# Products of zeros on TensorE in the waits of a fused vision-text layer, and two pieces of a tail in another order

### Which function is being tuned?

```python
h = tok(x)                                   # patches + four shifted projections, layernorm
h = concatenate([h, txt], axis=1)            # 16 x 324 x 128
h = h + attention(layernorm(h))              # 8 heads of 16, decay 0.9
f = layernorm(h)
h = h + experts_top1(f) + gelu(f @ sw1.T) @ sw2.T
```

### What does the change do?

VectorE fills a tile `idle` with zeros. `turn_over` issues n products of it with itself, 128x128 by 128 columns, into a PSUM region that the next real work overwrites. It is called ahead of the wait for the patch weights, ahead of the waits in `tokens` and `turn_xin` for the images listed, and behind `gates` in each step from 5 on. In `turn_xin` the wait for the rows moves behind the other waits and the products. In the first group of the shared expert, product q = 1 now goes into bank 0 behind the first GELU, and q = 2 into bank 2 behind `pos_done`.

```diff
+        idle = sb("idle", [P, P])
...
-            return shared_ps[q % 2] if c == 0 else quad[:, q, :]
+            return shared_ps[q // 2 if q < 3 else 0] if c == 0 else quad[:, q, :]
...
+        TURNS_AHEAD_OF_WEIGHTS = 26
+        TURNS_AHEAD_OF_TOKENS = {0: 20, 1: 24, 2: 22}
+        TURNS_AHEAD_OF_SCORES = 3
+        TURNS_AHEAD_OF_ROWS = {0: 20, 1: 5, 15: 8}
...
+            def turn_over(into, n):
+
+                for _ in range(n):
+                    nc.tensor.matmul(into, idle[:, :], idle[:, :], start=True, stop=True)
...
+                if i in TURNS_AHEAD_OF_TOKENS:
+                    turn_over(quad[:, 1, 0:P], TURNS_AHEAD_OF_TOKENS[i])
                 pe.wait_ge(s["grid_done"], i + 1)
...
             def turn_xin(i):
 
-                pe.wait_ge(s["xin_done"], i + 1)
-
                 if i >= 4:
                     pe.wait_ge(s["nt_copied"], i - 3)
                 elif i > 0:
                     pe.wait_ge(s["xt_copied"], i)
                 if i == 3:
                     pe.wait_ge(s["mixed_s"], TILES)
+                if i in TURNS_AHEAD_OF_ROWS:
+                    turn_over(quad[:, 1, 0:P] if i < 2 else xt_ps[:, 0:P], TURNS_AHEAD_OF_ROWS[i])
+                pe.wait_ge(s["xin_done"], i + 1)
...
                 if at(5):
                     gates(n - 5)
+                    turn_over(xt_ps[:, 0:P], TURNS_AHEAD_OF_SCORES)
                 if at(3):
                     scores(n - 3, 1)
                     mix_input(n - 3, 0)
+            pe.wait_ge(s["idle_made"], 1)
+            turn_over(quad[:, 1, 0:P], TURNS_AHEAD_OF_WEIGHTS)
             pe.wait_ge(s["w_in"], 16)
...
-                elif c == 0 and q == 1:
+                elif c == 0 and q == 2:
                     pe.wait_ge(s["pos_done"], 1)
                 elif c == 0:
-                    pe.wait_ge(s["gelu_done"], q - 1)
+                    pe.wait_ge(s["gelu_done"], 1 if q == 1 else 2)
...
+            nc.vector.memset(idle[:, :], 0.0).then_inc(s["idle_made"], 1)
             nc.vector.memset(warm[:, :], 0.0).then_inc(s["warm_made"], 1)
```

More of the change, by code:

```diff
@@ L282, in build @@
         down_ps = [quad[:, 2, 0:P], quad[:, 3, 0:P]]
-        names = """const_in const_late txt_late warm_made par_in w_in qkvw_in txt_in expert_in shared_in
+        names = """const_in const_late txt_late warm_made idle_made par_in w_in qkvw_in txt_in expert_in shared_in
             pad_made pad_written rows_tail grid_init
```

### Where does the old version spend its time?

One profiled execution on the slowest core, in us unless ns is written; L12 is line 12 of the kernel. 1 busy time (PEld: TensorE's weight loads), 2 busy tenths in 40 slices (PEclk: granted clock), 3 DMA queues, 4 the chain that ended last, 5 costly groups with the idle time before them and its releaser, 6 DMA issues. The chain is left out here.

```text
span 472.2 us, 13300 instructions
## 1 busy us (share of the span) xinstructions
PE 427.0 (90%) x4174; PEld 331.8 (70%) x4175; DVE 267.7 (57%) x905; ACT 229.9 (49%) x562; POOL 292.1 (62%) x346
## 2 busy tenths in 40 slices
PE   3578899999999999998899999999999999999990
PEld 2455556666666665654446766778999999999990
DVE  1237999999999699999855551101333333333330
ACT  2445667777777477775453433243323332233320
POOL 4347656667676566676433667731777777776771
PEclk9668999999999799999779999999999999999996
DMA  8941002323333032111102329433787888888830
GB/s 299 351 142 55 20 11 76 103 78 103 103 82 101 18 98 74 52 30 52 52 16 55 107 83 297 129 87 80 233 263 239 275 249 264 252 259 246 262 102 0
DMA packets 48502, 63.76 MB, mean 135 GB/s; under 512 B 6278, under 2 KB 37512, under 8 KB 48322
## 3 DMA queue, kind: packets, MB, share of 16 engines
q1 hardware_dynamic: 43778, 54.32, 38.0%
q0 software_dynamic: 4384, 8.06, 5.5%
q10 hardware_dynamic: 288, 0.70, 0.4%
HBM read 49.11 MB, written 12.27 MB: 130 GB/s over the span
## 5 line engine op out<-in xcount | busy, mean ns | idle before, releaser
L664 POOL DMA_INDIRECT out<-work,token_buf x48 | 48.9, 1019 | 22.3 <-issue 19.8
L655 POOL DMA_INDIRECT work<-base_rows,token_buf x48 | 49.0, 1022 | 17.0 <-issue 13.5
L1532 DVE TENSOR_TENSOR work<-quad,const_sb 98x784 f32<-98x784 f32 (+1 forms) x48 | 50.5, 1052 | 7.6 <-PE quad L1083 7.4
L994 PE MATMUL bank<-x_sb,patch_w_sb 128*128 128x196 f32 x180 | 49.2, 375 | 6.1 <-DMA patch_w_sb<-in_patch_w 6.1
L1430 PE MATMUL quad<-w_sb,x_sb 128*128 x384 | 50.8, 275 | 0.0
L1413 PE MATMUL bank<-row_t,w_sb 128*128 128x128 f32 x384 | 50.8, 275 | 0.0
L607 POOL DMA_INDIRECT sorted_rows<-packed,slot_of x41 | 40.0, 976 | 16.0 <-issue 12.4
L1430 PEld LDWEIGHTS quad<-w_sb,x_sb 128*128 128x128 f32 x384 | 46.7, 192 | 0.2 <-issue 0.2
L1413 PEld LDWEIGHTS bank<-row_t,w_sb 128*128 128x128 f32 x384 | 46.7, 192 | 0.0
L952 ACT ACTIVATE row_t<-bank 128x128 f32<-128x128 f32 x48 | 13.3, 278 | 68.0 <-PE bank L1400 68.0
L1037 PE MATMUL bank<-qkv_w_sb,xin_t 128*128 128x384 f32 x96 | 43.6, 539 | 2.6 <-ACT xin_t L780 1.4
(11 more groups left out here) (154 smaller groups left out, 938.1 us busy)
## 6 DMA issues: line engine op xcount, KB each, us to landing
w_sb<-in_w SPq DMA_DIRECT2D x48, 512.0 KB
x_sb<-in_x SPq DMA_DIRECT2D x15, 588.0 KB, 4.3
token_buf<-sorted_rows SPq DMA_DIRECT2D x48, 66.0 KB
rows<-base_rows SPq DMA_DIRECT2D x10, 256.0 KB, 4.4
base_rows<-rows SPq DMA_DIRECT2D x10, 256.0 KB, 3.6
w_sb<-in_w SPq DMA_DIRECT2D x1, 2048.0 KB, 9.2
base_rows<-rows SPq DMA_DIRECT2D x16, 98.0 KB
base_rows<-rows SPq DMA_DIRECT2D x16, 64.0 KB
```

What stands on the lines that cost most here:

```text
L655: nc.gpsimd.indirect_dma_start(out=base_c[:, off % 4, :], out_offset=None, in_=base_rows, in_offset=bass.IndirectOffsetOnAxis(ap=id_of(off ...
L664: nc.gpsimd.indirect_dma_start(out=out_rows, out_offset=bass.IndirectOffsetOnAxis(ap=id_of(off), axis=0), in_=fin_c[:, off % 4, :], in_off ...
L994: mm = nc.tensor.matmul(patch_ps(i), patch_w_sb[:, k, :], x_sb[:, i % 3, k, :], start=(k == 0), stop=(k == KC - 1))
L1532: nc.vector.tensor_tensor(probs[0:w, t % 2, :, 0:w].rearrange("p (r e) n -> p r e n", e=2), score_ps(t), const("causal")[0:w, 0:w].unsquee ...
```

### How long did it take before?

| what | value |
|---|---|
| time, median of 3 runs | 479.81 us (472.6 to 480.39) |
| time of the profiled execution | 474.09 us |
| its span in the trace | 472.2 us |
| mean granted TensorE clock | 0.951 |
| TensorE busy | 427.0 us (90%) |
| VectorE busy | 267.7 us (57%) |
| ScalarE busy | 229.9 us (49%) |
| GpSimd busy | 292.1 us (62%) |

### What was predicted before the run?

The prediction took TensorE to bound the kernel nearly everywhere except at the start. Its sum was 474.1 + 3 + 2 - 2.5 - 4 = 472.6 us; it predicted 472.5 us, range 464 to 482.

### Faster or slower?

New time over old: 1.0154, so slower.

| | before | after |
|---|---|---|
| median | 476.63 us (472.6 to 480.39, 4 runs) | 481.8 us (481.02 to 482.53, 4 runs) |
| profiled execution, its span | 474.09 us, 472.2 us | 482.53 us, 480.6 us |
| second scores of the first image start | 45.96 us | 51.26 us |
| second scores of image 12 start | 206.22 us | 214.17 us |
| last counting product of the tail | 268.41 us | 276.81 us |

The kernel became slower: the ratio of the times, after to before, is 1.0154, with a 95% interval from 1.0082 to 1.0226; whether the loss exceeds 2% is open. Two of the four runs of the kernel before (480.39 and 479.81 us) fell into a slower state that the ratios here leave out, and its later medians were 473.6 us (19 runs) and 473.5 us (10 runs), so the two medians of the table understate the loss.

What follows compares the result with a forecast made beforehand.

Steps and rivals of the forecast that it cites:

- the tail: End of the kernel: reordered hidden products no longer sit 1.87 us behind the slots, the next two run at full speed; -4 us.
- the start: First images passing one after the other: surplus products of zeros against clock given back; comes out 3 us later.
- products ahead of the patch weights: Start, 26 products of zeros: said to fill a wait for a DMA, counted as nothing.
- 10 to 13 us of surplus: Start: 91 products, 24 us at 0.26 us each, against 10.4 us of wait; about 13 us too much, or 10.
- 8 us given back by the clock: Start: half the time of most products up to 48 us returns through a higher granted clock, about 8 us.
- the two prices forecast: Duration of one 128-column product: 0.26 us at full clock, perhaps nearer 0.22 us issued one behind the other without fresh weights.
- The three stretches: Start: 24 to 36 us at clock 0.64, stretching 8.83 us of work by about 3.2, and its two neighbours; about 8 us.
- the three products: Each of eleven steps, ahead of the second scores: 0.7 to 0.8 us go into a 0.55 us wait; +2 us.
- a dip of the clock: Steps, at 155 us (5 us at 0.56): goes if the products of zeros keep the clock up; -2.5 us.

### Why was the prediction wrong?

Between the two profiled executions the kernel went from 474.09 to 482.53 us, 8.4 us more (ratio 1.0154, 1.0082 to 1.0226); a gain of 2 us, to 472.5, was forecast. The main cause is that the products of zeros in the start last longer than the waits in which they stand: of the 8.4 us, 5.3 are lost before the second scores of the first image (51.26 us against 45.96; the second scores are the second of an image's three groups of score products). Taking these products out alone brought the kernel after from 481.8 to 476.4 us, 5.4 us back. The second cause is an edit that looks like housekeeping: waiting for the normalised rows last instead of first. That edit alone took the kernel before from 473.5 to 480.7 us, and undoing it alone in the kernel after (for all images but 0, 1 and 15, where products of zeros stand ahead of the rows) brought 2.9 us back (478.9). A kernel with both undone was not run.

Three steps of the forecast failed: the tail, forecast at -4 us, came to +0.45; the moved wait, which had no term, cost 4.4; and the start, forecast at +3, cost 5.3, as its products ahead of the patch weights were put at nothing. The first two turn the forecast gain into a loss, the third adds to it. Point by point:

- **The start, forecast at +3 us, measured +5.3.** The forecast set 10 to 13 us of surplus against 8 us given back by the clock. The kind of cause was right: a product takes 0.22 us, the lower of the two prices forecast, and 91 of them don't fit into 10.4 us of waits. Both terms were smaller than forecast. TensorE works in the order written, so the delays add up along one chain: the surplus holds the first tokens by 2.0 us, the first rows by 3.4 and the third image's tokens by 2.0, together 7.4 us, and the patches start 2.7 us late. Of these 10.1 us 4.8 come back: 1.6 in the first patches (2.16 us instead of 3.77), 2.3 between the transposes of the first rows and the third image's grid (9.33 us instead of 11.60), the rest in small pieces. The three stretches that the forecast named for its 8 us come to 6.9 (6.38 us of work at a granted clock of 0.67 from 12 to 24 us, 8.83 at 0.64, 9.87 at 0.84 from 36 to 48 us).
- **The 26 products ahead of the patch weights, forecast as nothing.** They are the step by which the start was missed: they end 2.7 us after the weights had let the patches start before, and without these 2.7 us the surplus and what came back differ by 2.6 us, near the 3 forecast. Of their 52 records 18 ran in the first 3.90 us and 36 in the next 3.90. At the later rate all of them would have ended at about 6.7 us, an estimate, 0.6 us behind the old start of the patches at 6.13; so some 2.1 of the 2.7 us are the slow first records.
- **The steps, forecast at +2 us for the three products and -2.5 for a dip of the clock.** Both sizes were near. With the rows waited for first, the kernel with the three products runs from the second scores of image 1 to those of image 12 in 145.65 us and without them in 144.28, so they cost 1.4 us. The dip at 155 us is gone, and its step had taken 15.93 us instead of 13.03. But the kernels without the three products also ran that stretch without a dip, so that the products prevent it is not shown.
- **The moved wait, which the forecast left out.** This is the step that failed for the pipeline. The kernel after needs 149.26 us for the stretch that takes 145.65 with the wait moved back: 3.6 us, and about 0.8 more in the step before, which takes 13.65 us in every kernel with the wait last and a steady clock, and 12.82 in the kernel before. The chain, as the traces show it: with the wait last, TensorE starts the transposes 0.11 us behind the rows instead of 0.06; VectorE's residual and the small operation behind it, of 24 elements a partition, move back by as little; GpSimd's product now starts first, and the operation takes 1.43 us or a little more instead of 0.18. With this edit alone the steps took 13.88 us instead of 13.03; with the edit undone, and no products ahead of the scores, 13.03. In the changed kernel the three products hold the rest of the step back as well, and VectorE is held only in every second step (12.94 and 14.29 us).
- **The tail, forecast at -4 us, measured +0.45.** The forecast took the wait of 1.87 us for the slots, the places of the routed tokens, as the only thing ahead of the moved product, a first one of the shared expert. Its new place waits for the first GELU, behind a table load of 1.28 us on ScalarE, and in the kernel before that GELU had ended 0.9 us after the slots were there. TensorE waited 2.81 us at the new place, and the clock behind it fell to 0.50 (0.55 before), so the next such product took 2.08 us for its pair of records and not half of it. The new order of the tail was not run by itself.

Put together: 5.3 for the start, 4.4 for the moved wait, 1.4 for the three products, 0.45 for the tail, less 2.9 for the dip, is 8.65 us; measured were 8.4.

The idea that products of zeros keep the clock up isn't wrong for the start itself: from 24 to 36 us the granted clock was 1.00 instead of 0.64. With the products cut to the measured waits the second scores of the first image came at 41.84 us, 4.1 us ahead of the kernel before, and the whole took 474.1 us, which can't be told from the kernel before (ratio 1.0035, 0.9998 to 1.0073); the moved wait is in that kernel too. In its profiled execution, the slowest of ten, the clock fell to 0.56 in the step behind the products, and that step took 17.09 us. Why it falls just there stays open.

The Trainium skill, page "SBUF — State Buffer", section "SBUF: two separate sides", describes the port pair that VectorE and GpSimd share as an exclusive lock, which a VectorE operation with two inputs in SBUF takes against a GpSimd operation that reads SBUF: whichever starts first has it for its whole length, and the other is blocked. The traces agree on who is held: started within 0.01 us of GpSimd's product, the operation takes 0.18 us, and 0.04 to 0.07 us behind it 1.43 to 1.46; operations with an input in PSUM beside the same product (the rotations, 0.42 us) aren't held. The hold lasts over two GpSimd products in a row, 0.64 and 0.86 us, and doesn't end with the first of them.

### What carries over to other kernels?

Size filler work by the wait that it stands in, at the duration of one filler instruction, and follow its surplus along the chain: a list of waits that becomes empty can mean that the filler is what is now waited for. An edit of the order of waits is an edit of the timing, and where VectorE and GpSimd run side by side as here, 0.05 us can decide which of them is held. When a product is moved away from one wait, look up when the next thing that it needs is ready, before counting the old wait as gained.

### What was unexpected of the hardware?

A wait that comes last in TensorE's list was answered 0.05 us later than the same wait first (0.11 us against 0.06 from the end of the rows to the weight load), with the idle time put down to issue. A VectorE operation of 24 elements a partition took 1.43 to 1.46 us behind two products of GpSimd and 0.18 us when it started with the first of them. Through that, taking work away made the kernel slower: without the three products ahead of the second scores it took 487.9 us instead of 481.8. In the execution of it whose clock stayed highest (0.990) it still took 485.15 us.
